# Gathering rows three steps ahead instead of two in the first edge pass of a graph network

**Profiler page.** One profiled execution on the slowest core, in us unless ns is written; L12 is line 12 of the kernel. 1 busy time (PEld: TensorE's weight loads), 2 busy tenths in 40 slices (PEclk: granted clock), 3 DMA queues, 4 the chain that ended last, 5 costly groups with the idle time before them and its releaser, 6 DMA issues. The chain is left out here.

```text
span 7516.9 us, 123677 instructions
## 1 busy us (share of the span) xinstructions
PE 6431.8 (86%) x33230; PEld 3632.4 (48%) x33230; DVE 5381.5 (72%) x11036; ACT 3067.2 (41%) x7353; POOL 3836.9 (51%) x2846
## 2 busy tenths in 40 slices
PE   8976666665788689878886979999999999999998
PEld 7843333333555588876665953333333333333332
DVE  6665556554666699973334858888888888888886
ACT  6732222224878577755444842222222222222221
POOL 6224444444777333337774015555555555555554
PEclk8888888887999788889888989999999999999999
DMA  8865555553444344444444877878877888788886
GB/s 293 323 212 152 148 149 151 151 150 63 68 70 70 106 157 161 161 131 68 69 67 114 299 250 271 276 277 279 277 272 275 276 280 278 274 278 278 276 280 198
DMA packets 766744, 1490.37 MB, mean 198 GB/s; under 512 B 178764, under 2 KB 295692, under 8 KB 766536
## 3 DMA queue, kind: packets, MB, share of 16 engines
q1 hardware_dynamic: 571016, 1215.09, 46.9%
q0 software_dynamic: 174048, 177.15, 13.3%
q10 hardware_dynamic: 21600, 97.20, 3.4%
HBM read 1182.90 MB, written 306.12 MB: 198 GB/s over the span
## 5 line engine op out<-in xcount | busy, mean ns | idle before, releaser
L1684 POOL TENSOR_TENSOR e_rs<-e_rs,e_a 128x1024 f32<-128x1024 f32 x392 | 927.8, 2367 | 1269.4 <-DVE e_rv L1904 1269.4
L676 POOL DMA_INDIRECT table_X<-e_so,e_si x392 | 724.5, 1848 | 763.8 <-ACT e_so L579 596.9
L1891 DVE TENSOR_TENSOR e_ft<-e_tb,e_a 128x1536 f32<-128x1536 f32 x392 | 688.5, 1756 | 391.3 <-PE e_tb L1977 391.3
L1994 PE MATMUL e_acc<-e_rs,e_w 128*64 128x512 f32 x3136 | 926.7, 603 | 8.3 <-POOL e_rs L1684 8.3
L1994 PE MATMUL e_acc<-e_rv,e_w 128*64 128x512 f32 x2352 | 780.9, 597 | 0.0
L2003 PE MATMUL e_acc<-e_ft,e_w 128*32 128x512 f32 x4704 | 751.5, 598 | 0.0
L1904 DVE TENSOR_TENSOR e_rv<-e_rv,e_a 128x1536 f32<-128x1536 f32 x392 | 687.2, 1753 | 0.8 <-DMA e_rv<-e_spill_v 0.8
L1891 DVE TENSOR_TENSOR e_ft<-e_tb,e_xv 128x1536 f32<-128x1536 f32 x392 | 685.4, 1748 | 0.0
L959 PE MATMUL e_front<-ident,e_xx 128*128 128x128 f32 x784 | 156.5, 352 | 421.8 <-ACT z_dst L824 421.8
L1899 DVE TENSOR_TENSOR e_rs<-e_rs,e_a 128x1024 f32<-128x1024 f32 x392 | 477.4, 1218 | 18.9 <-DMA e_rs<-e_spill_s 18.9
L1491 POOL TENSOR_SCALAR n_zh<-n1b_h,n_zb 128x160 f32<-128x160 f32 x392 | 261.2, 675 | 440.9 <-ACT n1b_h L289 440.9
(11 more groups left out here) (208 smaller groups left out, 15268.3 us busy)
## 6 DMA issues: line engine op xcount, KB each, us to landing
e_rs<-e_spill_s SPq DMA_DIRECT2D x784, 512.0 KB, 5.7
e_rv<-e_spill_v SPq DMA_DIRECT2D x1568, 192.0 KB, 6.0
e_ev<-in_ea SPq DMA_DIRECT2D x196, 384.0 KB, 4.5
e_es<-in_ea SPq DMA_DIRECT2D x98, 512.0 KB
e_xv<-e_spill_v SPq DMA_DIRECT2D x196, 192.0 KB
table_AGG<-n_zero ACTq DMA_DIRECT2D x49, 648.0 KB
n_a<-table_AGG SPq DMA_DIRECT2D x98, 324.0 KB, 4.0
table_HZ<-n_h ACTq DMA_DIRECT2D x49, 644.0 KB
```

What stands on the lines that cost most here:

```text
L676: pool.indirect_dma_start(self.core.d[self.table], bass.IndirectOffsetOnAxis(ap=self.index[at.b][:, t:t + 1], axis=0), self.out[at.b][:, t ...
L1684: pool.tensor_tensor(o, o, A0[at.b][:, :].unsqueeze(1).broadcast_to([P, 2, GR]), ALU.mult).then_inc(ss_made.sem, 1)
L1891: dve.tensor_tensor(FT[c % 2][:, 3 * h:3 * h + 3, :], TB[2 * (c % 2) + h][:, :].unsqueeze(1).broadcast_to([P, 3, GR]), x[at.b][:, :, :], A ...
L1994: ins = pe.matmul(AS[S * half:S * (half + 1), :], lhs, rhs, start=j < 2, stop=True, skip_group_check=True)
```

**Timings so far.**

| | us |
|---|---|
| median of 3 runs | 7513.35 (7509.36 to 7519.99) |
| the profiled execution | 7518.59, its span 7516.9 |
| stretch from the pass's first transposes to its last (L959) | 448.4 to 1738.0 |
| that stretch: busy PE, DVE, ACT, POOL (window 448 to 1740, 1292 us) | 880.22, 779.44, 349.10, 602.21 |
| that stretch: granted clock of TensorE, busy share of the DMA engines | 0.82 of full speed, 0.54 |

**Reference program.**

```python
h = relu(layernorm(x))
e = edge_attr_32                       # 8 scalars and 8 vectors of an edge
xs, xv = split(h[dst]); es, ev = split(e)   # gathered rows
s = einsum('ea,eb,abc->ec', xs, es, W1) + einsum('eai,ebi,abc->ec', xv, ev, W2)
v = einsum('ea,ebi,abc->eci', xs, ev, W3) + einsum('eai,eb,abc->eci', xv, es, W4)
# (s, v), scaled, go through Wm and Wu, and are summed into the row of the edge's src
```

**Change tried.** GpSimd's gathers in step g fetch the rows of step g+3 instead of step g+2. The buffers stay two, so the gather waits until ScalarE has spread step g+1, not step g. The loads of the gather's indices on the DMA queue of SyncE move one step ahead likewise. Ahead of the loop three steps are gathered, the third after step 0 has been spread.

```diff
             @block.gpsimd
             def _(pool):
-                for g in (0, 1):
+                for g in range(3):
+                    if g == 2:
+                        pool.wait_ge(spread.sem, spread.at(At.of(0)))
                     for t in range(T):
                         ga.fetch(pool, At.of(g), t)
...
                     if at.within(1, n):
                         sc.add(pool, at.back(1), 0)
                         sc.add(pool, at.back(1), 1)
-                    if at.within(-2, n):
-                        pool.wait_ge(spread.sem, spread.at(at))
+                    if at.within(-3, n):
+                        pool.wait_ge(spread.sem, spread.at(at.next()))
                         for t in range(T):
-                            ga.fetch(pool, at.back(-2), t)
+                            ga.fetch(pool, at.back(-3), t)
                     if at.within(1, n):
                         sc.add(pool, at.back(1), 2)
                         sc.add(pool, at.back(1), 3)
-                walk(pool, n, body, lag=1, ahead=2)
+                walk(pool, n, body, lag=1, ahead=3)
...
-                for g in (0, 1):
+                for g in range(3):
                     ga.index_of(sp, At.of(g))
 
                 def body(at):
                     copied(at)
                     sc.sp(sp, at)
-                    if at.within(-2, n):
-                        ga.index_of(sp, at.back(-2))
-                walk(sp, n, body, ahead=2)
+                    if at.within(-3, n):
+                        ga.index_of(sp, at.back(-3))
+                walk(sp, n, body, ahead=3)
```

**Forecast.** The prediction took a ring through ScalarE's copy, GpSimd's scatters and gathers to bound the first edge pass. Cutting it leaves GpSimd setting 19 to 19.5 us instead of 27 us, saving 375 us in 48 steps: 7138 us, range 7070 to 7225.

**Effect.** Change in run time: -5.6%.

The kernel after takes 7095.94 us (median of 4 runs, 7085.16 to 7106.62) against 7516.67 us before (4 runs), a ratio of 0.9441 with a 95% interval of 0.9420 to 0.9462: 421 us less. The profiled executions differ by 7516.9 - 7105.0 = 411.9 us in span.

What follows compares the result with a forecast made beforehand.

Steps and rivals of the forecast that it cites:

- the ring: First edge pass: scatters await ScalarE's copy, gathers follow them, ScalarE awaits the gathered rows, 12.0 us a step; the change cuts it.
- No engine was full before: First edge pass, 27 us a step: VectorE busy 15.9 us, TensorE 18.1 us, GpSimd 13.0 us.
- nothing outside the pass would change: Outside the first edge pass the change was expected to alter nothing.
- No wait is added: The gather's buffer is free for the step after, as ScalarE spreads it ahead of the copy the scatters wait for.
- GpSimd would set the step afterwards: First edge pass after the change: GpSimd's scatters, gathers and landing wait set the step, 19 to 19.5 us.
- the landing: On GpSimd, the next step's scatter has to wait for the last one's landing, some 2 us.
- The size of that step: First edge pass after the change: 19 to 19.5 us a step, a gain of about 7.8 us in 48 steps, 375 us.
- all as slow as the first ones of a step: GpSimd's scatters in the first edge pass were expected at 2.87 us each, with VectorE always busy.
- The sum itself: GpSimd's step: 15.4 us of scatters, gathers and gaps, some 2 us of landing and slower scatters, giving 19 to 19.5 us.
- The way to end slower: Denser GpSimd and DMA load stretches the eight transfers beyond 27 us a step, giving 7550 us; very unlikely, slower 0.02.

**Why the prediction was right, and which of its terms were off.**

The main cause, as predicted, is a ring that the change cut. Before it, ScalarE copied a step's merged rows out, GpSimd waited for that copy, issued two scatters and then the four gathers, and the very next rows that ScalarE needed were those just gathered: it waited 12.0 us in each step (442.3 us in 37). After the change this wait is 0.0 us, and a step takes 18.2 us instead of 26.7; the pass lost 410 us of the profiled 411.9 us. One turn of the ring filled the whole step. In the step read, GpSimd's two scatters and four gathers take 11.3 us, 1.7 us later ScalarE spreads the rows, 2.4 us later TensorE turns them, 8.7 us later it comes to the merging matmuls, which stand behind the transposes in its program, and 3.1 us later the copy is out and the next scatter starts: 27.2 us. That the place of the gathers behind the scatters' wait was the cause is shown by putting them in front of the scatters with the lead left at two steps: 7123.4 us, 386 of the 421 us. ScalarE still waited 4.6 us a step there; with the third step of lead it waits for nothing.

Point by point:

- No engine was full before, and nothing outside the pass would change: right. TensorE, VectorE and GpSimd had 18.1, 15.9 and 13.0 us of work in 27 us, and outside the pass the two traces differ by 2 us.
- No wait is added by gathering three steps ahead into two buffers, because the buffer has been spread by then: right. GpSimd's gathers waited for nothing but 1.5 us in 750.
- GpSimd would set the step afterwards, with the landing of the last scatters: right, and shown. Moving two gathers behind the last scatters, so that they cover the landing, took the step from 18.2 to 17.4 us and the kernel to 7049.9 us (0.939 of before, where the change alone is 0.944); taking 1.75 us of work off VectorE didn't shorten it, but made it 21.8 us.
- The size of that step was put at 19 to 19.5 us; it is 18.2 us, and the gain 421 us (410 us of it in the pass of the traces) instead of 375 us. Two terms were mis-sized, and the errors worked against each other. The scatters were expected to be all as slow as the first ones of a step, 2.87 us, because VectorE would be always busy. Their mean went down instead, from 2082 to 1580 ns, and GpSimd's issue took 13.6 us: by the timelines in the last section, a scatter is lengthened by the product of VectorE that it starts behind, and VectorE's busy share, which rose, does not tell that. The other term is the landing, put at some 2 us; the idleness that it ends is 4.6 us. With the attribute loads cut to a quarter it was 3.4 us, so about a quarter of it goes with these loads.
- The sum itself doesn't come out as stated. Four scatters of 2.87 us, four gathers of 1.17 us, eight gaps of 0.3 us and 2 us of landing make 20.6 us; 19.3 us come out only if a scatter is put at 2.55 us, the mean of the first two of a step (2.87 and 2.23 us). From 20.6 us, 5.0 us too much issue and 2.6 us too little landing lead to the 18.2 us. That the forecast of the time came so near is in part luck.
- The way to end slower, transfers stretched beyond 27 us a step by the denser load: it did not come. But the same sort of stretching showed when VectorE's work was cut: steps of 21.8 us, 7267.2 us in all.
- Not in the prediction: the granted clock rose from 0.81 to 1.00 of full speed in the pass, as TensorE no longer stood idle for 8.8 us of each step. It is not the main part of the gain. With filler matmuls in that gap the kernel before ran at 1.00 too and took 7509.3 us, the same as without; its steps after the third were 26.8 us, where they were 27.4 us without fillers and are 18.3 us after the change. The fillers held up the transposes by 1.5 us a step, so the clock alone is worth some 2.0 us a step to the ring, an estimated 90 us in the 45 steps after the third. The first three steps, which the ring had not held, took 71.9 instead of 51.1 us with the fillers, and that hid the small gain. What the full clock is worth in the changed kernel, where TensorE is busy for 16.8 of 18.2 us, no run measured.

The Trainium skill, page "DMA: Bandwidth & Descriptors", section "Anatomy of one DMA — SWDGE (gpsimd) path", puts the fixed cost of such a DMA at about 2.0 us and says that most of it is the receipt from the target memory. The traces show more for these accumulating scatters, 3.4 us of idleness with fewer other transfers and 4.6 us with all of them; this idleness also holds the moving of the rows and GpSimd's start after it.

**What to carry to other kernels.**

Look for the wait that stands in front of a prefetch in the same engine's program: here the prefetch two steps ahead was late, though its buffer was free, because GpSimd's queue first waited for a result of the present step. Moving the prefetch ahead of that wait, or giving it one more step, cuts the ring without a new buffer (12.0 us of waiting a step became 0). Then look at which wait is bare in the new order: splitting the gathers so that some stand behind each pair of scatters hid most of a landing and gave some 40 us more.

Don't expect that less work on an engine which doesn't set the step is free of harm: it moves the transfers and the issue of others, and here cost 171 us.

**What the runs showed of the hardware.**

A scatter issued by GpSimd takes 1.55 to 1.65 us in some places and up to 3.2 us in others, and the difference goes with what VectorE does at its start. Scatters (POOL) and the products of VectorE (DVE) beside them, first in the kernel before, then in the kernel after:

```profile
1003.36 3.42 DVE L910 TENSOR_TENSOR e_ev<-e_ev,e_xv 128x1536 f32<-128x1536 f32 x2
1003.66 2.87 POOL L676 DMA_INDIRECT table_X<-e_so,e_si  x1 [12.16 <-ACT e_so L579]
1006.70 0.95 DVE L638 TENSOR_TENSOR e_early<-e_sm,ident 128x768 f32<-128x768 f32 x1
1006.84 2.23 POOL L676 DMA_INDIRECT table_X<-e_so,e_si  x1 [0.30 <-issue]
```

```profile
1001.80 3.42 DVE L902 TENSOR_TENSOR e_ve<-e_ev,e_t 128x1536 f32<-128x1536 f32 x2 [0.26 <-issue]
1001.82 1.55 POOL L676 DMA_INDIRECT table_X<-e_so,e_si  x1 [4.76 <-DMA table_X<-e_so,e_si]
...
1011.87 1.61 POOL L676 DMA_INDIRECT table_X<-e_so,e_si  x1 [0.30 <-issue]
1012.23 3.43 DVE L921 TENSOR_TENSOR e_vx<-e_xv,e_es 128x1536 f32<-128x1536 f32 x2
1013.79 1.63 POOL L676 DMA_INDIRECT table_X<-e_so,e_si  x1 [0.31 <-issue]
```

Where a scatter starts just behind the start of a VectorE product of two tiles in SBUF, its end lies 1.4 to 1.5 us behind the end of that product. In the kernel before one starts at 1003.66, 0.3 us after the first of a pair of products of 1.75 us each; that product ends at about 1005.1 and the scatter at 1006.53. The next one starts 0.14 us after a product of 0.95 us that ends at 1007.65, and ends at 1009.07. In the run that left out 1.75 us of VectorE's products a step and three quarters of the attribute loads it is 1010.12, a product of 1.75 us from 1009.61 and the end at 1012.86. It holds over the whole pass: behind the long products the distance is 1.42 to 1.49 us in the kernel before (47 scatters) and 1.42 to 1.50 us in the run that left out products alone (89 scatters). In the changed kernel the last scatter of a step starts so late in such a product, 1.56 us after its start (1013.79), that the same distance leaves it at 1.63 us. Where the scatter starts first (1011.87, the product at 1012.23), it takes 1.61 us, and VectorE isn't lengthened by it either. Beside a product with one operand in PSUM (scatter at 1001.82, product at 1001.80) it takes 1.55 us.

The Trainium skill, page "SBUF — State Buffer", section "Who interferes with whom", says that a VectorE instruction with two inputs in SBUF and a GpSimd instruction that reads SBUF contend for a shared port, and that the order of issue decides who is blocked. The traces agree as far as the scatter that comes second waits; that VectorE is blocked when it comes second they don't show. The same section reports a probe in which `tensor_tensor` did not stall a DMA; here it went with scatters longer by up to 1.6 us, and the measurement decides. All this was read from the timelines and not tried by a run of its own.

The landing of a scatter depends on what stands around it: GpSimd idled 3.2 to 3.4 us for it with the attribute loads cut to a quarter, 4.6 us with all of them beside and behind it, and 7.0 us where products of VectorE were left out and the loads fell straight on it.
